# A tabulated convolution weight stored position by position, with channel and half inside, in a two-layer kernel

## The chip, the cores and the metric

One core of a Trainium2 chip runs the whole kernel. The metric is the device time of one execution in microseconds (us). Three executions of the kernel before took 5960.76, 5969.12 and 5972.48 us; the median is 5969.12.

## What is computed

The input x is 8 images of 192 channels of 128 x 128 pixels, in float32. Layer 0 is x plus a channel attention (group normalisation, 1x1 convolution, depthwise 3x3 convolution, 4 heads, projection). Layer 1, the last one, is x plus a tall depthwise convolution with a circular width. Cut to what matters:

```python
def _L1_conv_ref(X, weights, bias):          # weights: (C, 1, 1, 16)
    X_cat = jnp.concatenate([X, X[:, :, :, :-1]], axis=-1)
    idx = jnp.arange(target_width) * P // target_width   # target_width 128, P 16
    kernel = weights[:, :, :, idx]
    out = lax.conv_general_dilated(X_cat, kernel, (1, 1), 'VALID', feature_group_count=C, ...)
    return out + bias[None, :, None, None]

x = x + _L0_conv_ref(_gn(x), ...)
x = x + _L1_conv_ref(_gn(x), L1_conv_weights, L1_conv_bias)
```

So every channel of the last layer is convolved along its rows with 128 weights, circularly: 16 values, each repeated 8 times. For one channel this is a product of the image with a circulant 128 x 128 matrix of its weights.

## The kernel before, in words

**Layer 0** fills about 5230 us. It works image by image on all engines, and the change touches it only at its start. SP loads the constants (L353 to L367; N_CONST on L343 counts them, and VectorE, ScalarE, POOL and TensorE wait for all of them), then 16 copies of the depthwise weights (L369) and stores zeros to the borders of the scratch tensors (L371 to L382). VectorE makes the table of the last layer (L1164 to L1170): for each half of the channels (96 partitions) and each of two periods, it spreads the 16 weights to 128 positions in float16 (hi, L1168) and takes the rest (lo, L1169). SP waits for table_made and stores the table to wide_table in DRAM (L384 to L386), and only then loads the first rows of x for the statistics (L389 and after). POOL waits for the stored table (table_stored) before it clears borders and builds the band matrices of the depthwise convolution.

**wide_table** (L80) is [192 channels, 2 halves, 256 positions] in float16: for a channel and a half, two periods of the 128 weights.

**The last layer** (from L1501) goes through 8 groups of 24 channels (CG), and in each through the 8 images, two at a time (s = 0, 1). One group and one image is a step; there are 64. Its queues and engines:

- SP loads for each step the image of z, the output of layer 0 split in two float16 parts (load_z, L1544 to L1551): zin[:, s] is [row position, h, part, channel], one run of 12 KB per partition, so a channel's 128 columns are 48 elements apart. A load waits until TensorE is through with the step two before. The table of a group, wide[:, g % 2], is [24 channels, 2 halves, 128 positions] per partition and is loaded by load_wide (L1536 to L1542) with one DMA that has a partition step of one element: partition p gets positions p + 1 to p + 128 of the two periods. It is issued one group ahead, after the first pair of z loads of the group before.
- TensorE (L1573 to L1602) runs 5 matmuls per channel, all with a piece of zin as stationary operand: z_hi with w_hi (L1596), z_hi with w_lo (L1597), z_hi with the identity (L1598), z_lo with w_hi (L1599), z_lo with the identity (L1600). The convolution goes to one PSUM bank and the plain image to another. The table is the moving operand and is read backwards. Four channels (QUAD) share a bank, a step has 6 such quads (QUADS), and three banks of each kind rotate; a quad waits until VectorE has emptied the bank three quads before (quad_out).
- ScalarE (from L1604) scales and shifts the plain image of each channel into mixed_out (L1618), after TensorE's quad. It waits for mixed_out's slot (out_free).
- VectorE (from L1623) adds the scaled convolution (L1651), after ScalarE's quad.
- POOL (L1560 to L1571) stores mixed_out, one step at a time: it waits for the six quads of VectorE, issues the store (L1567), waits until it has landed, and frees the slot. So stores are in series.

The matmul lines that the change touches are the slices `wide[:, gs_, c, 0, ::-1]` and `wide[:, gs_, c, 1, ::-1]`, which name w_hi and w_lo.

Of the kernel before, what the change touches and what calls it, by code (L numbers as in the profile page):

```python
# [5 lines left out]
B, C, H, W = 8, 192, 128, 128  # L6
# [3 lines left out]
PIECES, PIECE = 16, 8  # L10
# [3 lines left out]
P = 128  # L14
# [3 lines left out]
HQK = 2 * HC  # L18
# [35 lines left out]
CG = 24  # L54
CGROUPS = C // CG
# [4 lines left out]
def conv_kernel(nc, x, w_qk, w_dw, masks_in, select_in, w_proj_t, temperature, wide_w, wide_t, bias,  # L60
                group_sel, ident_in, res_eye_in, out):
    f32, f16 = mybir.dt.float32, mybir.dt.float16
    ALU = mybir.AluOpType
# [4 lines left out]
    with ctx:  # L68
        def sb(name, shape, dt=f32):
            return stack[-1].enter_context(nc.sbuf_tensor(name, shape, dt))  # L70

        def sem(name):
            return ctx.enter_context(nc.semaphore(name))
# [3 lines left out]
        z_dram = nc.dram_tensor("z_scratch", [B, P, CGROUPS, H, 2, CG], f16).ap()  # L77
        yv_dram = nc.dram_tensor("yv_scratch", [B, Y_ROWS, 2, C, WP], f16).ap()
        y_dram = nc.dram_tensor("y_scratch", [Y_ROWS, 2, QK, WP], f16).ap()
        tab_dram = nc.dram_tensor("wide_table", [C, 2, 2 * W], f16).ap()  # L80


        t_mean = sb("t_mean", [P, B, GROUPS])
# [32 lines left out]
        def view(at, parts, shape, dt=f32):  # L116
            size = 4 if dt == f32 else 2
            n = 1
            for k in shape:
                n *= k  # L120
            v = space[0:parts, at // 4:(at + n * size) // 4]
            if dt != f32:
                v = v.bitcast(dt)
            names = " ".join(f"d{i}" for i in range(len(shape)))
            return v.rearrange(f"p ({names}) -> p {names}", **{f"d{i}": k for i, k in enumerate(shape)})
# [25 lines left out]
        ystage = view(13824, P, [NQ * LOAD_ROWS + LOAD_ROWS + HALF, 2, WP], f16)  # L151
        y2v = [view(24192 + s * GV * WP * 2, P, [GV, WP], f16) for s in range(2)]

        table = view(12288, HQK, [2, 2, 2 * W], f16)
        wide_tmp = view(16384, HQK, [2, PIECES])
        eye_tmp = view(17408, P, [C])
        wv_tmp = view(26112, P, [2, C])
        wcol = view(27648, P, [TG + GV, TAPS])
# [53 lines left out]
        table_made = sem("table_made")  # L212
        table_stored = sem("table_stored")
# [126 lines left out]


        PRODUCTS = [(0, 0, 0), (0, 1, 0), (1, 0, 0), (2, 0, 1), (2, 1, 1)]
        N_CONST = 13  # L343
        BELOW = Y_ROWS - H - 1
        ZERO_IN = -(-BELOW * QK * 2 * WP // (P * W))
        ZERO_STORES = 2 * (B + 1)
# [5 lines left out]
        def _(sp):  # L352
            for dst, src in (  # L353
                (gsel[:, :, :], group_sel), (ident[:, :], ident_in),
                (eye_tmp, res_eye_in),
                (temp[:, :], temperature.rearrange("(a h) -> a h", a=1).to_broadcast([HC, HEADS])),

                (stage[:, 1, 0, 0:QK], w_qk[0:CA, 0:QK]),
                (stage[0:CB, 1, 1, 0:QK], w_qk[CA:C, 0:QK]),
                (stage[CB:P, 1, 1, 0:QK], w_qk[CA:C, 0:QK]),  # L360
                (wv_tmp[:, 0, :], w_qk[0:CA, QK:3 * C]),
                (wv_tmp[0:CB, 1, :], w_qk[CA:C, QK:3 * C]),
                (wv_tmp[CB:P, 1, :], w_qk[CA:C, QK:3 * C]),
                (masks, masks_in),
                (wide_tmp[:, 0, :], wide_w[0:HQK, :]), (wide_tmp[:, 1, :], wide_w[HQK:C, :]),
            ):
                sp.dma_start(dst, src).then_inc(const_loaded, 16)  # L367
            for r in range(2 * TR):
# [12 lines left out]
                store_zeros(yv_dram[b, 0:1, :, :, :])  # L381
                store_zeros(yv_dram[b, H + 1:Y_ROWS, :, :, :])  # L382

            sp.wait_ge(table_made, 2)  # L384
            for part in range(2):
                sp.dma_start(tab_dram[part * HQK:(part + 1) * HQK, :, :], table[:, part, :, :]).then_inc(table_stored, 16)  # L386


            def load_first(j, slot):  # L389
# [234 lines left out]
        def _(pool):  # L624
# [7 lines left out]

            pool.wait_ge(const_loaded, 16 * N_CONST)
            pool.wait_ge(taps_in, 16 * 2 * TR)
# [57 lines left out]
        def _(act):  # L692
            act.wait_ge(const_loaded, 16 * N_CONST)
            nc.scalar.activation(ident16[:, :], ident[:, :], ACT.Copy)
# [173 lines left out]
        def _(pe):  # L868
# [252 lines left out]
            tbank = misc[0][:, :].bitcast(f16)  # L1121
            pe.wait_ge(const_loaded, 16 * N_CONST)
            pe.wait_ge(consts_made, 1)
# [15 lines left out]
        def _(dve):  # L1139
# [3 lines left out]
            def link(ins):  # L1143

                chain[1] += 1
                ins.then_inc(step_v, 1)
                dve.wait_ge(step_v, chain[0] + chain[1])

            dve.wait_ge(const_loaded, 16 * N_CONST)

# [10 lines left out]
                link(nc.vector.tensor_tensor(w1[:, 1, :, o0:o1], w, w1[:, 0, :, o0:o1], ALU.subtract))  # L1161
            dve.sem_inc(w1_made, 1)

            for part in range(2):  # L1164
                src = wide_tmp[:, part, :].rearrange("p (n c) -> p n c", c=1).to_broadcast([HQK, PIECES, PIECE])
                for a in range(2):
                    hi, lo = [table[:, part, s, a * W:(a + 1) * W].rearrange("p (n c) -> p n c", c=PIECE) for s in range(2)]
                    link(nc.vector.tensor_copy(hi, src))  # L1168
                    link(nc.vector.tensor_tensor(lo, src, hi, ALU.subtract))  # L1169
                dve.sem_inc(table_made, 1)  # L1170

            def stats_load(b, at):
                n, slot, j = at
# [299 lines left out]
            with dve.Fori(0, H // (FIRST_SLOTS * FIRST_ROWS)) as j:  # L1473
                for slot in range(FIRST_SLOTS):
                    dve.wait_ge(first_loaded[slot], (j + 1) * 32)
                    for half in range(FIRST_ROWS // LOAD_ROWS):
                        n = (j * FIRST_SLOTS + slot) * (FIRST_ROWS // LOAD_ROWS) + half
# [26 lines left out]
        stack.pop()  # L1504
        layer1 = ctx.enter_context(ExitStack())
        stack.append(layer1)
        wide = sb("wide", [P, 2, CG, 2, W], f16)
        zin = sb("zin", [P, 2, H, 2, CG], f16)
        mixed_out = sb("mixed_out", [P, 2, CG, W])
        shift = sb("shift", [P, B, C])  # L1510
# [9 lines left out]
        wide_in = [sem("wide_in0"), sem("wide_in1")]  # L1520
# [9 lines left out]
        @block1.sync  # L1530
        def _(sp):
            sp.dma_start(wsum_in[:, :], wide_t).then_inc(b_in, 16)
            sp.dma_start(bias_row[:, :], bias.rearrange("(a c) -> a c", a=1).to_broadcast([P, C])).then_inc(b_in, 16)
            sp.wait_ge(held_made, 1)

            def load_wide(g):  # L1536
                if g >= 2:
                    sp.wait_ge(quad_full, 2 * QUADS + (g - 1) * B * QUADS)

                sp.dma_start(wide[:, g % 2, :, :, :],  # L1540
                             bass.AP(tensor=tab_dram.tensor, offset=g * CG * 4 * W + 1,
                                     ap=[[1, P], [4 * W, CG], [2 * W, 2], [1, W]])).then_inc(wide_in[g % 2], 16)  # L1542

            def load_z(g, i):  # L1544
                for s in range(2):

                    sp.wait_ge(quad_full, (g * B + i * 2 + s) * QUADS + QUADS)
                    sp.dma_start(zin[:, s, :, :, :].rearrange("p h s c -> p (h s c)"),
                                 z_dram[bass.ds(i * 2 + s, 1), :, g, :, :, :]
                                 .rearrange("b p h s c -> p (b h s c)")).then_inc(z_in[s], 16)  # L1550

            load_wide(0)
            for g in range(CGROUPS):
                load_z(g, 0)
                if g + 1 < CGROUPS:
                    load_wide(g + 1)
                with sp.Fori(1, B // 2) as i:
                    load_z(g, i)
# [14 lines left out]
        @block1.tensor  # L1573
        def _(pe):
            pe.sem_inc(quad_full, 2 * QUADS)
            pe.wait_ge(b_in, 32)
            pe.wait_ge(held_made, 1)

            nc.tensor.matmul(psum[7][:, 0:C], held[:, :], wsum_in[:, :], start=True, stop=True).then_inc(wsum_ps, 1)
            with pe.Fori(0, CGROUPS // 2) as gp:  # L1580
                for gs_ in range(2):
                    pe.wait_ge(wide_in[gs_], (gp + 1) * 16)
                    pe.sem_inc(carried, 1)
                    with pe.Fori(0, B // 2) as i:
                        for s in range(2):
                            step = gp * (2 * B) + gs_ * B + i * 2 + s
                            pe.wait_ge(z_in[s], (gp * B + gs_ * (B // 2) + i + 1) * 16)
                            for q in range(QUADS):
                                pe.wait_ge(quad_out, step * QUADS + q + 1)
                                for k in range(QUAD):  # L1590
                                    c = q * QUAD + k
                                    z_hi, z_lo = zin[:, s, :, 0, c], zin[:, s, :, 1, c]
                                    w_hi, w_lo = wide[:, gs_, c, 0, ::-1], wide[:, gs_, c, 1, ::-1]
                                    conv = psum[q % 3][:, k * W:(k + 1) * W]
                                    res = psum[3 + q % 3][:, k * W:(k + 1) * W]
                                    nc.tensor.matmul(conv, z_hi, w_hi, start=True, stop=False, skip_group_check=True)  # L1596
                                    nc.tensor.matmul(conv, z_hi, w_lo, start=False, stop=False, skip_group_check=True)  # L1597
                                    nc.tensor.matmul(res, z_hi, ident16[:, :], start=True, stop=False, skip_group_check=True)  # L1598
                                    nc.tensor.matmul(conv, z_lo, w_hi, start=False, stop=True, skip_group_check=True)  # L1599
                                    last = nc.tensor.matmul(res, z_lo, ident16[:, :], start=False, stop=True,  # L1600
                                                            skip_group_check=True)
                                last.then_inc(quad_full, 1)  # L1602
# [101 lines left out]
```

## Time and profile before

| what | value |
|---|---|
| median of three executions | 5969.12 us |
| the profiled execution, its own time | 5974.93 us |
| its span | 5973.3 us |
| mean granted clock of TensorE | 0.952 |
| TensorE busy | 5170.1 us (87% of the span) |
| weight loads busy | 4340.5 us (73%) |
| VectorE busy | 3755.0 us (63%) |
| ScalarE busy | 2913.6 us (49%) |
| POOL busy | 1678.5 us (28%) |
| HBM traffic | 229 GB/s over the span |

The profile is one execution of the program. Busy time of an engine is time in which it had an instruction under way; matmuls overlap, so TensorE's busy time is not its rate, and the distance between the starts of two matmuls is. The granted clock is the share of TensorE's full clock (2.4 GHz) that it was given; 0.5 is 1.2 GHz. A row of the timeline gives the start, the duration, the engine, the line of the kernel, the operation, what it writes and reads, and in brackets how long the engine was idle before it and what ended that. SPq and POOL rows with DMA_DIRECT2D are issues of transfers, and their durations are those of the issue.

### The profile page before, as it was taken

What the parts mean: (1) busy time and instruction counts of PE and PEld (TensorE: products, weight loads), DVE (VectorE), ACT (ScalarE), POOL (GpSimd) and SP (SyncE); (2) the same over time, 40 slices, a digit from 0 to 9 for tenths busy, and PEclk for the clock granted to TensorE, in tenths of its full rate; (3) what the DMA queues carried; (4) which work ended last, traced back from release to release, by engine and by line L of the source; (5) the groups of instructions that cost most, each with busy time, mean ns of one, the idle gap of its engine ahead of it and who ended that gap; (6) DMA issues with size and microseconds to landing.
All of it is one profiled execution on the core that took longest, in us unless ns stands there. A gap on an engine that the chain in (4) does not pass through costs nothing. (4 is left out here: it accounts for less than half of the span.)

```text
span 5973.3 us, 264369 instructions
## 1 busy us (share of the span) xinstructions
PE 5170.1 (87%) x107186; PEld 4340.5 (73%) x107186; DVE 3755.0 (63%) x7968; ACT 2913.6 (49%) x6260; POOL 1678.5 (28%) x1682
## 2 busy tenths in 40 slices
PE   0799989888998899888989898989998899978887
PEld 0577767777777777776777677767777777867777
DVE  6665666566656766576656665666567665555655
ACT  0453445344544445344534453445444453467777
POOL 7102620064005600361017300740056003811111
PEclk9899999999999999999999999999999999988988
DMA  5898889887997899788978798889977996699998
GB/s 158 214 254 217 228 218 254 213 222 207 253 240 208 212 238 252 203 216 227 254 206 232 206 255 217 225 212 241 251 205 213 235 250 177 173 275 294 307 295 263
DMA packets 1677458, 1377.17 MB, mean 231 GB/s; under 512 B 1295776, under 2 KB 1474800, under 8 KB 1657200
## 3 DMA queue, kind: packets, MB, share of 16 engines
q1 hardware_dynamic: 1651184, 1266.80, 79.2%
q0 software_dynamic: 25600, 100.67, 5.9%
q8 instruction: 510, 8.36, 0.6%
q14 instruction: 164, 1.34, 0.1%
HBM read 819.34 MB, written 547.90 MB: 229 GB/s over the span
## 5 line engine op out<-in xcount | busy, mean ns | idle before, releaser
L895 PE MATMUL bank<-bands,space 128*128 128x48 f16 x76032 | 2120.0, 184 | 262.3 <-issue 170.3
L895 PEld LDWEIGHTS bank<-bands,space 128*128 128x128 f16 x76032 | 2058.9, 98 | 337.3 <-issue 203.5
L1233 DVE TENSOR_TENSOR space<-bank,space 128x512 f16<-128x512 f32 (+1 forms) x1280 | 810.3, 639 | 610.0 <-ACT space L719 606.4
L719 ACT ACTIVATE space<-bank 128x512 f16<-128x512 f32 (+1 forms) x1280 | 716.9, 560 | 824.8 <-PE bank L880 435.2
L735 ACT ACTIVATE rows_sp<-bank 128x384 f16<-128x384 f32 (+1 forms) x1056 | 497.6, 481 | 914.4 <-PE bank L895 910.2
L1248 DVE TENSOR_TENSOR rows_sp<-bank,rows_sp 128x384 f16<-128x384 f32 (+1 forms) x1056 | 556.4, 544 | 597.3 <-ACT rows_sp L735 590.1
L672 POOL MEMSET space<- 128x384 f32 x8 | 3.3, 418 | 2991.6 <-DVE m L1335 2991.6
L880 PE MATMUL bank<-xa_hi,w 128*128 (+1 forms) x2048 | 629.7, 389 | 100.3 <-DVE xb L1226 69.8
L1618 ACT ACTIVATE mixed_out<-bank,shift,t_sd 128x128 f32<-128x128 f32 x1536 | 556.6, 474 | 172.3 <-PE bank L1600 128.9
L880 PE MATMUL bank<-xb,w 128*128 (+1 forms) x2048 | 625.9, 388 | 3.5 <-issue 3.5
L955 PE MATMUL bank<-m,rows_sp 128*128 128x192 f16 x5120 | 590.1, 249 | 24.7 <-DVE space L1268 16.6
L1651 DVE SCALAR_TENSOR_TENSOR mixed_out<-bank,t_s,mixed_out 128x128 f32<-128x128 f32 x1536 | 432.8, 345 | 281.1 <-ACT mixed_out L1618 277.6
L663 POOL TENSOR_TENSOR sq<-space 128x384 f32<-128x384 f32 x512 | 424.8, 830 | 576.3 <-ACT space L753 531.4
L1268 DVE SCALAR_TENSOR_TENSOR space<-bank,space 128x192 f16<-128x192 f32 x1024 | 316.1, 349 | 421.2 <-ACT space L753 418.7
L666 POOL TENSOR_TENSOR space<-space,sq 128x384 f32<-128x384 f32 x512 | 516.9, 1009 | 40.2
L664 POOL TENSOR_TENSOR space<-space 128x384 f32<-128x384 f32 x512 | 518.2, 1012 | 0.0
L1596 PE MATMUL bank<-wide,zin 128*128 128x128 f16 x1536 | 379.9, 247 | 141.9 <-DVE mixed_out L1651 129.6
L749 ACT ACTIVATE space<-bank 128x384 f16<-128x384 f32 x512 | 251.9, 492 | 472.0 <-DMA z_scratch<-space 255.4
L742 ACT ACTIVATE rows_sp<-bank 128x384 f16<-128x384 f32 (+1 forms) x528 | 254.1, 483 | 383.8 <-PE bank L941 179.6
L955 PEld LDWEIGHTS bank<-m,rows_sp 128*128 128x128 f16 x5120 | 393.1, 99 | 37.1 <-issue 20.6
L880 PE MATMUL bank<-xa_lo,w 128*128 (+1 forms) x1024 | 397.9, 389 | 0.0
L880 PEld LDWEIGHTS bank<-xb,w 128*128 128x128 f16 x2048 | 204.3, 100 | 253.8 <-issue 21.8
(154 smaller groups left out, 8438.8 us busy)
## 6 DMA issues: line engine op xcount, KB each, us to landing
y_scratch<-space SPq DMA_DIRECT2D x768, 288.0 KB, 7.6
space<-y_scratch SPq DMA_DIRECT2D x176, 864.0 KB, 6.6
space<-y_scratch SPq DMA_DIRECT2D x88, 1728.0 KB, 7.8
space<-yv_scratch SPq DMA_DIRECT2D x176, 864.0 KB, 4.6
stage<-in_x SPq DMA_DIRECT2D x480, 256.0 KB, 4.2
zin<-z_scratch SPq DMA_DIRECT2D x64, 1536.0 KB, 7.7
out<-mixed_out POOLq DMA_DIRECT2D x64, 1536.0 KB, 9.1
z_scratch<-space SPq DMA_DIRECT2D x168, 576.0 KB, 5.2
```

The costliest lines, as they stand in the source:

```text
L663: nc.gpsimd.tensor_tensor(sq[:, :], zf[:, slot, :], zf[:, slot, :], ALU.mult).then_inc(pool_step, 1)
L664: nc.gpsimd.tensor_tensor(sum_z, sum_z, zf[:, slot, :], ALU.add).then_inc(pool_step, 1)
L666: nc.gpsimd.tensor_tensor(sum_q, sum_q, sq[:, :], ALU.add).then_inc(z_summed, 1)
L719: nc.scalar.activation(slab[:, :, 0, 1:1 + W], rows(bank[:, 0:nr * W]), ACT.Copy).then_inc(y_hi, 1)
L735: nc.scalar.activation(tile_out(q, 0, nr), tile_in(s, q, nr), ACT.Copy).then_inc(qk_hi, 1)
L880: last = nc.tensor.matmul(bank[:, :], w1[:, low, wblk, c0:c1], win[blk], start=k == 0, stop=k == len(PRODUCTS) - 1, skip_group_check=True)
L895: last = nc.tensor.matmul(bank[:, i * BAND:i * BAND + nr * TC], tile[:, g_in + i, dx:dx + W], bands[:, w_low, g_band + i, dx, 0:nr * TC], ...
L955: nc.tensor.matmul(out_ps, vt[:, r, blk * P:(blk + 1) * P], m16[:, low, wblk, :], start=n == 0, stop=False, skip_group_check=True)
L1233: nc.vector.tensor_tensor(slab[:, :, 1, 1:1 + W], rows(bank[:, 0:nr * W]), slab[:, :, 0, 1:1 + W], ALU.subtract).then_inc(y_split, 1)
L1248: nc.vector.tensor_tensor(tile_out(q, 1, nr), tile_in(s, q, nr), tile_out(q, 0, nr), ALU.subtract)\
L1618: last = nc.scalar.activation(mixed_out[:, s, c, :], psum[3 + q % 3][:, k * W:(k + 1) * W], ACT.Identity, scale=sd[:, c // GC:c // GC + 1] ...
L1651: last = nc.vector.scalar_tensor_tensor(mixed_out[:, s, c, :], psum[q % 3][:, k * W:(k + 1) * W], sc[:, c // GC:c // GC + 1], mixed_out[:, ...
```

## The change

The table is laid out the other way round. In DRAM it is now [group, 256 positions, 24 channels, 2 halves]; in SBUF a group's table is [128 positions, 24 channels, 2 halves] per partition, so that partition p gets one contiguous run of 128 x 24 x 2 float16 numbers (12 KB), which begins 96 bytes after that of partition p - 1. The moving operand of the three table matmuls is now every 48th element, backwards. The constant wide_w comes from the host with each of the 16 weights already repeated 8 times and positions first (128 x 192 instead of 192 x 16, one DMA instead of two), VectorE makes the table with two operations in place of eight (hi and lo interleaved), and the store writes runs of 24 x 2 numbers, once for each of the two periods.

```diff
--- before.py
+++ after.py
@@ -77,7 +77,7 @@
         z_dram = nc.dram_tensor("z_scratch", [B, P, CGROUPS, H, 2, CG], f16).ap()
         yv_dram = nc.dram_tensor("yv_scratch", [B, Y_ROWS, 2, C, WP], f16).ap()
         y_dram = nc.dram_tensor("y_scratch", [Y_ROWS, 2, QK, WP], f16).ap()
-        tab_dram = nc.dram_tensor("wide_table", [C, 2, 2 * W], f16).ap()
+        tab_dram = nc.dram_tensor("wide_table", [CGROUPS, 2 * W, CG, 2], f16).ap()
 
 
         t_mean = sb("t_mean", [P, B, GROUPS])
@@ -151,8 +151,8 @@
         ystage = view(13824, P, [NQ * LOAD_ROWS + LOAD_ROWS + HALF, 2, WP], f16)
         y2v = [view(24192 + s * GV * WP * 2, P, [GV, WP], f16) for s in range(2)]
 
-        table = view(12288, HQK, [2, 2, 2 * W], f16)
-        wide_tmp = view(16384, HQK, [2, PIECES])
+        table = view(12288, P, [C, 2], f16)
+        wide_tmp = view(16384, P, [C])
         eye_tmp = view(17408, P, [C])
         wv_tmp = view(26112, P, [2, C])
         wcol = view(27648, P, [TG + GV, TAPS])
@@ -340,7 +340,7 @@
 
 
         PRODUCTS = [(0, 0, 0), (0, 1, 0), (1, 0, 0), (2, 0, 1), (2, 1, 1)]
-        N_CONST = 13
+        N_CONST = 12
         BELOW = Y_ROWS - H - 1
         ZERO_IN = -(-BELOW * QK * 2 * WP // (P * W))
         ZERO_STORES = 2 * (B + 1)
@@ -362,7 +362,7 @@
                 (wv_tmp[0:CB, 1, :], w_qk[CA:C, QK:3 * C]),
                 (wv_tmp[CB:P, 1, :], w_qk[CA:C, QK:3 * C]),
                 (masks, masks_in),
-                (wide_tmp[:, 0, :], wide_w[0:HQK, :]), (wide_tmp[:, 1, :], wide_w[HQK:C, :]),
+                (wide_tmp, wide_w),
             ):
                 sp.dma_start(dst, src).then_inc(const_loaded, 16)
             for r in range(2 * TR):
@@ -381,9 +381,10 @@
                 store_zeros(yv_dram[b, 0:1, :, :, :])
                 store_zeros(yv_dram[b, H + 1:Y_ROWS, :, :, :])
 
-            sp.wait_ge(table_made, 2)
+            sp.wait_ge(table_made, 1)
             for part in range(2):
-                sp.dma_start(tab_dram[part * HQK:(part + 1) * HQK, :, :], table[:, part, :, :]).then_inc(table_stored, 16)
+                sp.dma_start(tab_dram[:, part * W:(part + 1) * W, :, :].rearrange("g p c s -> p g (c s)"),
+                             table.rearrange("p (g c) s -> p g (c s)", c=CG)).then_inc(table_stored, 16)
 
 
             def load_first(j, slot):
@@ -1161,13 +1162,9 @@
                 link(nc.vector.tensor_tensor(w1[:, 1, :, o0:o1], w, w1[:, 0, :, o0:o1], ALU.subtract))
             dve.sem_inc(w1_made, 1)
 
-            for part in range(2):
-                src = wide_tmp[:, part, :].rearrange("p (n c) -> p n c", c=1).to_broadcast([HQK, PIECES, PIECE])
-                for a in range(2):
-                    hi, lo = [table[:, part, s, a * W:(a + 1) * W].rearrange("p (n c) -> p n c", c=PIECE) for s in range(2)]
-                    link(nc.vector.tensor_copy(hi, src))
-                    link(nc.vector.tensor_tensor(lo, src, hi, ALU.subtract))
-                dve.sem_inc(table_made, 1)
+            link(nc.vector.tensor_copy(table[:, :, 0], wide_tmp))
+            link(nc.vector.tensor_tensor(table[:, :, 1], wide_tmp, table[:, :, 0], ALU.subtract))
+            dve.sem_inc(table_made, 1)
 
             def stats_load(b, at):
                 n, slot, j = at
@@ -1504,7 +1501,7 @@
         stack.pop()
         layer1 = ctx.enter_context(ExitStack())
         stack.append(layer1)
-        wide = sb("wide", [P, 2, CG, 2, W], f16)
+        wide = sb("wide", [P, 2, W, CG, 2], f16)
         zin = sb("zin", [P, 2, H, 2, CG], f16)
         mixed_out = sb("mixed_out", [P, 2, CG, W])
         shift = sb("shift", [P, B, C])
@@ -1537,9 +1534,9 @@
                 if g >= 2:
                     sp.wait_ge(quad_full, 2 * QUADS + (g - 1) * B * QUADS)
 
-                sp.dma_start(wide[:, g % 2, :, :, :],
-                             bass.AP(tensor=tab_dram.tensor, offset=g * CG * 4 * W + 1,
-                                     ap=[[1, P], [4 * W, CG], [2 * W, 2], [1, W]])).then_inc(wide_in[g % 2], 16)
+                sp.dma_start(wide[:, g % 2, :, :, :].rearrange("p w c s -> p (w c s)"),
+                             bass.AP(tensor=tab_dram.tensor, offset=(g * 2 * W + 1) * CG * 2,
+                                     ap=[[CG * 2, P], [1, W * CG * 2]])).then_inc(wide_in[g % 2], 16)
 
             def load_z(g, i):
                 for s in range(2):
@@ -1590,7 +1587,7 @@
                                 for k in range(QUAD):
                                     c = q * QUAD + k
                                     z_hi, z_lo = zin[:, s, :, 0, c], zin[:, s, :, 1, c]
-                                    w_hi, w_lo = wide[:, gs_, c, 0, ::-1], wide[:, gs_, c, 1, ::-1]
+                                    w_hi, w_lo = wide[:, gs_, ::-1, c, 0], wide[:, gs_, ::-1, c, 1]
                                     conv = psum[q % 3][:, k * W:(k + 1) * W]
                                     res = psum[3 + q % 3][:, k * W:(k + 1) * W]
                                     nc.tensor.matmul(conv, z_hi, w_hi, start=True, stop=False, skip_group_check=True)
@@ -1688,7 +1685,7 @@
         "w_dw": np.concatenate([w_dw[order].reshape(TC, TG * TAPS), w_dw[2 * C:].reshape(TC, GV * TAPS)], axis=1),
         "masks": masks, "select": select,
         "w_proj_t": a["L0_conv_w_proj"].T, "temperature": a["L0_conv_temperature"].reshape(HEADS),
-        "wide_w": wide, "wide_t": wide.T, "bias": a["L1_conv_bias"],
+        "wide_w": np.repeat(wide.T, PIECE, axis=0), "wide_t": wide.T, "bias": a["L1_conv_bias"],
         "group_sel": group_sel,
         "ident": np.eye(P, dtype=np.float32),
         "res_eye": np.float32(UP ** 2) * np.concatenate([np.eye(CA, dtype=np.float32),
```

## Rows read from the trace of the kernel before

**Rows 1.** Timeline of TensorE; start, duration (us), line, operation, count of rows merged.

```profile
core 0 of [0], span 5973.3 us
...
5217.25 0.50 PE L941 MATMUL bank<-ident,rows_sp 128*128 128x128 f16 x6
...
5248.97 0.33 PE L1596 MATMUL bank<-wide,zin 128*128 128x128 f16 x1 [9.92 <-DMA zin<-z_scratch]
...
5251.02 0.31 PE L1600 MATMUL bank<-ident,zin 128*128 128x128 f16 x1
...
5300.48 0.23 PE L1597 MATMUL bank<-wide,zin 128*128 128x128 f16 x1
...
5302.94 0.23 PE L1600 MATMUL bank<-ident,zin 128*128 128x128 f16 x1
...
5959.52 0.23 PE L1600 MATMUL bank<-ident,zin 128*128 128x128 f16 x1
```

**Rows 2.** Stretches of the last layer; last columns: granted clock, DMA share, GB/s.

```profile
5263.00:5334.00 71.00, 58.07 (x843) 56.13 (x841) 47.34 (x168) 58.88 (x166) 10.13 (x7) 1.00 0.96 306
5684.00:5775.00 91.00, 72.27 (x955) 70.01 (x954) 53.93 (x192) 69.46 (x193) 10.81 (x9) 0.89 0.92 291
```

**Rows 3.** Groups by line, 5230 us to the end; busy us, mean ns, idle before.

```profile
L1618 ACT ACTIVATE mixed_out<-bank,shift,t_sd 128x128 f32<-128x128 f32 x1536 | 556.6, 474 | 172.3 <-PE bank L1600 128.9 <-POOLq L1570 41.4 <-issue 0.7
```

**Rows 4.** Timeline of POOL in the last layer: issues of the stores.

```profile
5263.07 1.59 POOL L1567 DMA_DIRECT2D out<-mixed_out  x1 [28.83 <-DVE mixed_out L1651]
...
5334.01 1.42 POOL L1567 DMA_DIRECT2D out<-mixed_out  x1 [8.36 <-DVE mixed_out L1651]
5346.82 1.42 POOL L1567 DMA_DIRECT2D out<-mixed_out  x1 [11.38 <-issue]
...
5963.76 1.43 POOL L1567 DMA_DIRECT2D out<-mixed_out  x1 [7.81 <-DMA out<-mixed_out]
```

**Rows 5.** Waits from 5230 us on; total us, times, longest us.

```profile
POOL out L1567 <- DVE mixed_out L1651: 348.8, 33, 28.8
...
PE bank L1596 <- DVE mixed_out L1651: 129.6, 114, 5.7
...
PE bank L1596 <- DMA zin<-z_scratch: 11.3, 3, 9.9
```

**Rows 6.** DMA issues; count, KB each, median us from issue to landing.

```profile
zin<-z_scratch SPq DMA_DIRECT2D x64, 1536.0 KB, 7.7
...
wide<-wide_table SPq DMA_DIRECT2D x8, 1536.0 KB, 18.3
```

**Rows 7.** Stretches in the opening of the last layer.

```profile
5240.00:5242.00 2.00, 0.00 (x0) 0.00 (x0) 1.83 (x6) 0.00 (x0) 0.00 (x0) 0.50 1.34 218
5246.00:5248.00 2.00, 0.00 (x0) 0.00 (x0) 1.83 (x6) 0.00 (x0) 0.00 (x0) 0.50 1.04 442
```

**Rows 8.** Timeline of SP's queue: the table's store and a table load.

```profile
28.69 1.62 SPq L386 DMA_DIRECT2D wide_table<-space  x2
30.35 47.85 SPq L392 DMA_DIRECT2D xa_lo<-in_x  x32
...
5330.66 1.13 SPq L1540 DMA_DIRECT2D wide<-wide_table  x1
```

**Rows 9.** Timeline of VectorE and TensorE in layer 0's start.

```profile
37.87 0.70 DVE L1479 BATCH_NORM_STATS2 stats<-xa_lo 128x512 f32 x1 [20.35 <-DMA xa_lo<-in_x]
...
185.94 4.24 PE L895 MATMUL bank<-bands,space 128*128 128x48 f16 x122 [10.33 <-DMA space<-y_scratch]
```

**Rows 10.** Weight loads by line and shape; busy us, mean ns.

```profile
L1598 PEld LDWEIGHTS bank<-ident,zin 128*128 128x128 f16 x1536 | 237.6, 155 | 0.0
...
L941 PEld LDWEIGHTS bank<-ident,rows_sp 128*128 128x128 f16 x3072 | 188.6, 99 | 194.0 <-DVE rows_sp L1254 89.8 <-DVE rows_sp L1259 71.6 <-issue 2.4
...
L884 PEld LDWEIGHTS bank<-xa_hi,w 128*64 128x64 f16 x1024 | 37.1, 111 | 54.0 <-issue 35.2
...
L913 PEld LDWEIGHTS bank<-rows_sp 128*96 128x96 f16 x4096 | 351.0, 123 | 42.4 <-issue 13.7
```

## The prediction

> **What bounds the kernel now.** I read first where the change can act. The span is 5973.3 us, and the last layer, which alone reads the weight table, runs from the first convolution matmul at 5248.97 us to the end [rows 1]. Ahead of it is layer 0, where the diff touches only the making and storing of the table.
>
> The last layer is 64 steps (8 channel groups, 8 images each). The stretches say what is full: from 5263 to 5334 us, in the first group, the DMA engines are at a share of 0.96 and TensorE's granted clock is 1.00; from 5684 to 5775 us the share is 0.92 and the clock 0.89 [rows 2]. A step costs ScalarE 8.7 us (556.6 us over 64) [rows 3], VectorE less. TensorE has 120 matmuls per step. At the full clock they start 64.7 ns apart (39 starts from 5300.48 to 5302.94 us [rows 1]), so it needs 7.8 us. The stores say how long a step lasts: in the first group 7 steps in 70.94 us (5263.07 to 5334.01), 10.13 us each; over all 63 intervals (to 5963.76) 11.12 us each [rows 4]. A store is issued only when the one before has landed. The waits agree: POOL waits 348.8 us for VectorE's results, TensorE 129.6 us for VectorE to free a bank and only 11.3 us for z [rows 5]. So no engine is full; DMA traffic, the chain of stores and short half-clock stretches of TensorE (2.4 GHz falls to 1.2 after it has stood waiting) share the bound. TensorE has 11.1 - 7.8 = 3.3 us of slack per step: that is the cover which the change spends.
>
> **The table load.** It moves 1536 KB, 8 times, and lands after 18.3 us, a z load of the same size after 7.7 us [rows 6]. Each of 128 partitions takes 24 x 2 runs of 256 bytes, 6144 pieces; after the change 128 pieces of 12 KB, as a z load has. In the opening of the layer, with nothing else under way, the queue moves 218 GB/s while the table is in flight and 442 GB/s once z is [rows 7]: 1.57 MB take 7.2 us in the one form and 3.6 in the other. The first table load is in front of the first z load on SP's queue, and TensorE waits for that z, so 3.6 us come straight off. The seven others share the DMA engines with stores and z loads; after the one issued at 5330.66 us [rows 8] the next stores are 12.8 us apart (5334.01 to 5346.82) instead of 10.1 [rows 4]. They would give back 7 x 3.6 = 25 us at most, and nothing once TensorE is slower than the transfers.
>
> **The start.** VectorE's eight table operations become two, and it stands idle behind them for 20.35 us, until 37.87 us [rows 9], so this is nothing. The loaded constant grows from 12 to 96 KB: 0.2 us at 442 GB/s, and one issue fewer makes up for that. The table's store turns from 192 pieces of 1 KB into 2048 of 96 bytes. It costs SP 1.62 us of issue now and stands ahead of the first loads of x at 30.35 us [rows 8], and POOL's band building waits for it. The nearest row for many small pieces is the table load, 7.2 us for 6144, so 2048 take 2.4 us, in place of well under one. I take +2 us (bounds 0 and +4). It stays on the path: VectorE's statistics wait for x, and TensorE's first tap matmul, at 185.94 us [rows 9], for the chain that starts with them. Net with the first load: -1.6 us, and the first matmul of the last layer starts at 5247.4 us.
>
> **The moving operand.** This term decides. Three of the five matmuls of each channel (L1596, L1597, L1599) read the table as moving operand; its neighbouring columns are 2 bytes apart now (backwards) and 96 bytes afterwards. The two identity matmuls keep adjacent columns. No moving operand in this trace has such a step, so I bound it. Low end: no cost, 64.7 ns. High end, from the stationary side, where zin has exactly this step of 96 bytes already: a weight load takes 155 ns against 99 for adjacent columns [rows 10], and the matmuls start 64.7 ns apart, against 56 for six with all operands adjacent ((0.50 - 0.22) / 5 [rows 1]). How many columns are fetched in that time? A load of 64 columns takes 111 ns and one of 96 takes 123, so 0.375 ns per column and a fixed 87 ns; by that 128 would take 135, yet they take 99 [rows 10], so a load of 128 fetches about four columns side by side. With the step each of the four streams takes 64.7 / 32 = 2.02 ns per column (from the gaps) or (155 - 87) / 32 = 2.1 ns (from the durations). A moving operand feeds its columns one after the other: 128 x 2.02 = 259 ns per matmul. Between the ends stands half the rate; a half-clock stretch shows what that gives, 108 ns (19 gaps from 5248.97 to 5251.02 us [rows 1]).
>
> I take the high end, 259 ns, because it comes from the only rows in which TensorE reads with this very step, and there each fetch is slowed about fivefold. Per channel 3 x 259 + 2 x 64.7 = 906 ns; per step x 24 = 21.7 us; x 64 = 1392 us. The point of balance is where a step reaches 11.1 us: (462.5 - 129.4) / 3 = 111 ns; above it TensorE is the bound, and every further nanosecond costs 72 x 64 ns = 4.6 us.
>
> The Trainium skill, page "SBUF — State Buffer", section "Specifications (TRN2)", says that a line of SBUF is 16 bytes, that full bandwidth needs at least two hits per line, and that each cross to a new line pays a penalty. By that rule, the trace agrees on the stationary side. [...]
>
> **Sum.** 5247.4 + 1392 + 13.8 us of tail (last matmul at 5959.52 us, end at 5973.3 [rows 1]) = 6653 us of span. The profiled execution took 5974.9 us, 1.6 over its span and 5.8 over the median of the three runs, 5969.1. So 6653 + 1.6 - 5.8 = **6649 us**, 11% slower. Its own range: 200 to 280 ns per stepped matmul, 6380 to 6745 us.
>
> **Rivals.** First, the step is free: the four streams of a weight load have slowed one another, each fetch costs 64.7 / 128 = 0.5 ns, and a lone stream keeps its pace. For it: matmuls behind a stepped weight load lose only 9 ns. Against: the load itself is 56 ns longer. Then TensorE keeps its slack and the transfers decide: 64 x 10.13 = 648 us, plus 7 table loads of 1.57 MB at the 306 GB/s of the first group [rows 2], 36 us: 5247.4 + 648 + 36 + 13.8 = 5945, by the same correction 5941 us, 0.5% faster. If the half-clock stretches stay, most of this is lost and it is no change.
>
> Second, half the rate, 108 ns. Per channel 324 + 129 = 453 ns, per step 10.9 us. TensorE is the bound by a hair, without waits and so without half clock, and the stores (10.1 us) just fit: 5247.4 + 696 + 13.8 = 5957, so 5953 us, 0.3% faster. It stands 3 ns from the point of balance: some more and it is no change, 8 ns more and it is slower. For it: a fetch that yields one column where it yielded two is the plainest loss; against it, the stationary side loses more than half.
>
> Third, the load does not become what the diff says: 12 KB runs are cut into small pieces again, because the source rows overlap from partition to partition. That costs 3.6 us at the front and up to 25 us in the two rivals above, and otherwise nothing in the forecast, where a step of 21.7 us hides a load of 18.3.
>
> **How the numbers follow.** I give the forecast 0.52, the free step 0.24, half the rate 0.24; the third rival goes with any of them and moves none across a bound by itself. A measurement of this kernel tells about 0.2% (12 us) from no change. The free step is faster in 0.19 and no change in 0.05; half the rate is faster in 0.14, no change in 0.07, slower in 0.03. Together: faster 0.33, same 0.12, slower 0.55. The cases lie on both sides, so the range reaches from just under the rivals to the top of the forecast: 5938 to 6730 us.
>
> **What would show it.** Right: L1596, L1597 and L1599 hold the next matmul back by about 259 ns, L1598 and L1600 by some 65; stores 21.7 us apart in every group; TensorE's granted clock 1.00 through the layer, its waits for VectorE near zero; ScalarE waiting for L1600; the DMA share near half; table loads landing in under 8 us; the first tap matmul within 4 us of 185.94. Wrong: gaps of 65 ns with stores 10 to 11 us apart (first rival), or 108 ns with stores 10.9 us apart (second); a table load still taking 18 us (third). If the gaps were about 259 ns and the total still far from 6649, something beside TensorE's rate moved.

## The result and the profile after

The kernel after takes 6683.2 us (median of 4 executions, 6679.5 to 6683.8) against 5964.9 (median of 4) for the kernel before: 1.1202 times as long, 95% interval 1.1186 to 1.1217. The forecast was 6649.

The profiled execution has a span of 6682.1 us, 708.8 more than before. Up to the first convolution matmul it has lost 5.1 us, from there to the last one 704.2 (1414.8 us instead of 710.5), and the tail is 0.5 shorter. So the place was the forecast one. Rows of the timeline of TensorE in the kernel after, one channel and the first matmul of the next, then the first and last matmul of the layer (L1593, L1594 and L1596 read the table, L1595 and L1597 the identity):

```profile
5254.03 0.44 PE L1593 MATMUL bank<-wide,zin 128*128 128x128 f16 x1 [7.21 <-DMA zin<-z_scratch]
...
5900.66 0.43 PE L1593 MATMUL bank<-wide,zin 128*128 128x128 f16 x1
5900.91 0.44 PE L1594 MATMUL bank<-wide,zin 128*128 128x128 f16 x1
5901.16 0.29 PE L1595 MATMUL bank<-ident,zin 128*128 128x128 f16 x1
5901.25 0.43 PE L1596 MATMUL bank<-wide,zin 128*128 128x128 f16 x1
5901.50 0.29 PE L1597 MATMUL bank<-ident,zin 128*128 128x128 f16 x1
5901.59 0.43 PE L1593 MATMUL bank<-wide,zin 128*128 128x128 f16 x1
...
6668.79 0.29 PE L1597 MATMUL bank<-ident,zin 128*128 128x128 f16 x1
```

Read the starts: 0.25 us behind each table matmul, 0.09 behind an identity matmul, where [rows 1] had 0.065 behind either. The medians over all 1536 of each line are 250, 251, 86, 250 and 84 ns, 921 ns per channel; x 24 = 22.1 us per step. The stores of the timeline of POOL say the same, 63 intervals in 1392.57 us:

```profile
5280.03 1.58 POOL L1564 DMA_DIRECT2D out<-mixed_out  x1 [38.75 <-DVE mixed_out L1648]
...
6672.60 1.43 POOL L1564 DMA_DIRECT2D out<-mixed_out  x1 [20.67 <-DVE mixed_out L1648]
```

The waits of the last layer, against [rows 5]; TensorE's own wait for VectorE has gone from the list, and the other engines wait for TensorE, directly or through one another:

```profile
POOL out L1564 <- DVE mixed_out L1648: 1341.7, 64, 38.8
DVE mixed_out L1648 <- ACT mixed_out L1615: 982.7, 384, 3.4
ACT mixed_out L1615 <- PE bank L1597: 853.6, 384, 18.5
```

The stretches, against [rows 2] and [rows 7]. Busy all the time, TensorE was granted half its clock (column 0.50), here and in the whole layer; the DMA share is 0.49. The second row is the opening, with the table's new load under way:

```profile
5900.00:6000.00 100.00, 100.00 (x544) 70.39 (x543) 30.40 (x108) 41.28 (x111) 5.99 (x5) 0.50 0.49 160
...
5247.00:5249.00 2.00, 0.00 (x0) 0.00 (x0) 1.83 (x6) 0.00 (x0) 0.00 (x0) 0.50 1.01 430
```

The DMA issues, against [rows 6]:

```profile
zin<-z_scratch SPq DMA_DIRECT2D x64, 1536.0 KB, 6.1
...
wide<-wide_table SPq DMA_DIRECT2D x8, 1536.0 KB, 10.8
```

And the start, SP's queue against [rows 8] and TensorE against [rows 9]:

```profile
28.24 1.89 SPq L386 DMA_DIRECT2D wide_table<-space  x2
30.17 29.96 SPq L393 DMA_DIRECT2D xa_lo<-in_x  x21
```

```profile
186.44 3.73 PE L896 MATMUL bank<-bands,space 128*128 128x48 f16 x98 [10.06 <-DMA space<-y_scratch]
```

### The profile page after: what moved, and what is told of

It is laid out like the page before. It is cut to its first block and busy times, and to the rows that moved or that the text cites. A ratio compares the mean times of both kernels' runs of the same rounds, so it can differ in the third digit from the quotient of the medians.

```text
span 6682.1 us, 264361 instructions
## 1 busy us (share of the span) xinstructions
PE 6018.7 (90%) x107186; PEld 4779.4 (72%) x107186; DVE 3757.2 (56%) x7962; ACT 2933.1 (44%) x6260; POOL 1676.1 (25%) x1682
## 5 line engine op out<-in xcount | busy, mean ns | idle before, releaser
L1615 ACT ACTIVATE mixed_out<-bank,shift,t_sd 128x128 f32<-128x128 f32 x1536 | 577.3, 456 | 853.6 <-PE bank L1597 853.6
L736 ACT ACTIVATE rows_sp<-bank 128x384 f16<-128x384 f32 (+1 forms) x1056 | 496.2, 480 | 901.9 <-PE bank L896 890.5
L1593 PE MATMUL bank<-wide,zin 128*128 128x128 f16 x1536 | 663.8, 432 | 7.2 <-DMA zin<-z_scratch 7.2
L1594 PE MATMUL bank<-wide,zin 128*128 128x128 f16 x1536 | 667.4, 434 | 0.0
L1596 PE MATMUL bank<-wide,zin 128*128 128x128 f16 x1536 | 664.3, 432 | 0.0
L1595 PE MATMUL bank<-ident,zin 128*128 128x128 f16 x1536 | 446.7, 291 | 0.0
L1597 PE MATMUL bank<-ident,zin 128*128 128x128 f16 x1536 | 444.0, 289 | 0.0
```

Of the source, the lines that this page charges most:

```text
L1615: last = nc.scalar.activation(mixed_out[:, s, c, :], psum[3 + q % 3][:, k * W:(k + 1) * W], ACT.Identity, scale=sd[:, c // GC:c // GC + 1] ...
```

## The experiments

In several kernels the table matmuls read the table's buffer with a chosen step, whatever numbers then lie there; their last layer computes no convolution, but has the same number, shape and order of instructions. The helper, with k the step in elements:

```diff
+table_flat = wide[:, gs_, :, :, :].rearrange("p c s w -> p (c s w)")
+def stepped(at, k):
+    n = at // k * 128 * k
+    return table_flat[:, n:n + 128 * k].rearrange("p (w k) -> p w k", k=k)[:, ::-1, at % k]
-w_hi, w_lo = wide[:, gs_, c, 0, ::-1], wide[:, gs_, c, 1, ::-1]
+w_hi, w_lo, w_hi2 = stepped(2 * c, K1), stepped(2 * c + 1, K2), stepped(2 * c, K3)
```

w_hi2 takes the place of w_hi in the third table matmul, z_lo with w_hi. One table for these kernels, with the kernels before and after: the time from the start of each of the five matmuls to the next start, median over the 1536 of its line, and what clock was granted through the last layer.

| kernel | steps | clock | behind the five matmuls, ns | per channel, ns |
|---|---|---|---|---|
| before | 1, 1, 1 | 1.0, with drops | 66, 65, 65, 66, 65 | 327 |
| one of three | 1, 48, 1 | 1.0 | 66, 228, 80, 55, 70 | 499 |
| steps 2, 4, 8 | 2, 4, 8 | 1.0 | 60, 102, 78, 214, 78 | 532 |
| two of three | 48, 48, 1 | 0.5 | 249, 252, 86, 107, 107 | 801 |
| steps 12, 16, 24 | 12, 16, 24 | 0.5 | 232, 240, 83, 266, 87 | 908 |
| step alone | 48, 48, 48 | 0.5 | 250, 251, 85, 250, 85 | 921 |
| after | 48, 48, 48 | 0.5 | 250, 251, 86, 250, 84 | 921 |
| after, adjacent stationary | 48, 48, 48 | 0.5 | 249, 251, 86, 249, 84 | 919 |

The six variants in this table stand on one execution each, the kernels that have an interval behind their ratio on 12.

**The step alone**, K = 48, 48, 48 in the kernel before, with its own table and load.

> The kernel before with its own table and its small-run load, but the three table matmuls read every 48th element backwards (other numbers of the table; the convolution is not computed). Theory: all of the loss is here: 250 ns behind each table matmul, 85 ns behind each identity matmul, stores 22.1 us apart, 6680 to 6690 us. Rival: where the table lies or how it is loaded matters too, then it stays more than 20 us away from that.

6672.9 us, one execution. The step by itself brings the whole loss: from the first to the last matmul of the layer it is 1418.6 us, against 1414.8 in the kernel after. The 7 to 17 us that are missing to the expected band lie ahead of the layer (its first matmul starts at 5239.4 us instead of 5254.0), and are within what executions of the kernel before differ by (5937 to 5987 us over all comparisons).

**The load alone**, table and load of the kernel after, K = 1, 1, 1.

> The kernel after with its table in the new layout and its 12 KB load, but the three table matmuls read adjacent columns (so they multiply by other numbers of the table, and the last layer's convolution is not computed). Theory: the step alone makes the loss and the load by itself is a small gain. Then the starts behind the table matmuls are 65 ns apart, stores about 10.1 to 11 us apart, the table load lands in some 9 to 12 us, and the whole takes 5930 to 5960 us, at best 28 us under the kernel before. Rival: the load in one run per partition costs something itself (it competes with stores), then over 5975.

5975.2 us, 1.0029 times the kernel before (1.0014 to 1.0045, 5957.0 us in this comparison). The rival holds, its bound of 5975 us just reached and the interval clear of 1: the load that lands sooner (11.6 us instead of 18.3) costs time. Its stores in the timeline of POOL, about the start of the third group:

```profile
5399.19 1.42 POOL L1564 DMA_DIRECT2D out<-mixed_out  x1 [9.17 <-issue]
5409.44 1.43 POOL L1564 DMA_DIRECT2D out<-mixed_out  x1 [8.83 <-DVE mixed_out L1652]
5427.06 1.42 POOL L1564 DMA_DIRECT2D out<-mixed_out  x1 [16.19 <-issue]
5438.85 1.42 POOL L1564 DMA_DIRECT2D out<-mixed_out  x1 [10.38 <-DVE mixed_out L1652]
```

The table load was issued at 5405.87 us, and the store that began at 5409.44 landed only after 16.1 us, so that the next one was 17.6 us behind it. So it goes after each of the five last loads, with intervals of 16.4 to 17.9 us; after the one before them it is 13.5. In the kernel before the longest is 14.9, after the load issued at 5330.66 us:

```profile
5346.82 1.42 POOL L1567 DMA_DIRECT2D out<-mixed_out  x1 [11.38 <-issue]
5361.67 1.42 POOL L1567 DMA_DIRECT2D out<-mixed_out  x1 [13.43 <-DMA out<-mixed_out]
```

**The load alone, spread.** Four DMAs of 32 positions in place of one; load_z issues one of them behind each of its z loads:

```diff
-load_z(g, 0)
-if g + 1 < CGROUPS:
-    load_wide(g + 1)
-with sp.Fori(1, B // 2) as i:
-    load_z(g, i)
+load_z(g, 0)
+for i in range(1, B // 2):
+    load_z(g, i, g + 1 if g + 1 < CGROUPS and i < 3 else None)
```

> The kernel with the load alone (table and 12 KB runs of the kernel after, adjacent columns in the table matmuls, so the convolution is not computed), with the load of the next group cut into four DMAs of 32 positions (3 KB runs), one behind each z load of the second and third pair. Theory: the load alone lost 0.3% because 1.5 MB in 12 KB pieces come in one lump beside a store, whose successor is then 16 to 18 us away at the start of a group; cut up, no interval is above some 13 us, and the total is 10 to 30 us below the load alone, at 5940 to 5955 us, 0.1 to 0.4% faster than before. Rival: the large pieces themselves hold the stores back, wherever they stand; then it stays at the time of the load alone, 0.2 to 0.4% slower than before.

5951.0 us, 0.9979 (0.9962 to 0.9996). The same bytes in runs of 3 KB, moved in four parts, no longer lose. So the loss comes from the way the load moves, one lump of 12 KB pieces, and not from its bytes. The edit both cuts the lump and shortens the pieces; which of the two did it is not separated by this run. In the one trace of each, the layer takes 687.7 us from its first matmul to its last, against 718.0 with the load in one lump and 710.5 in the kernel before. All but one of the intervals between stores are under 12.4 us; one of 13.6 stands against the expected 13.

**The kernel before, spread** (full computation; runs of 256 bytes, six DMAs of four channels by the same edit).

> The full computation and the layout of before; only the table load of the next group is cut into six DMAs of four channels, one behind each z load of the second to fourth pair of images. Theory: the load costs something only because it comes in one lump beside a store and a z load, so without the lump the intervals at the start of each group (12.8 and 14.9 us in one case) go to 10 to 11 us, and 10 to 20 us are saved. Rival: the bytes cost the same wherever they move, and the total stays within 10 us of before.

5945.6 us, 0.9973 (0.9955 to 0.9991): the saving is 16 us in the medians, and the longest interval between two stores is 12.5 us, no longer 14.9. Here the pieces have kept their 256 bytes, so this saving does come from cutting up the lump.

**Pairs** (full computation; only the two halves inside, a step of 2 elements, runs of 512 bytes, one DMA):

```diff
-tab_dram = nc.dram_tensor("wide_table", [C, 2, 2 * W], f16).ap()
+tab_dram = nc.dram_tensor("wide_table", [C, 2 * W, 2], f16).ap()
-wide = sb("wide", [P, 2, CG, 2, W], f16)
+wide = sb("wide", [P, 2, CG, W, 2], f16)
-bass.AP(tensor=tab_dram.tensor, offset=g * CG * 4 * W + 1, ap=[[1, P], [4 * W, CG], [2 * W, 2], [1, W]])
+bass.AP(tensor=tab_dram.tensor, offset=g * CG * 4 * W + 2, ap=[[2, P], [4 * W, CG], [1, 2 * W]])
-w_hi, w_lo = wide[:, gs_, c, 0, ::-1], wide[:, gs_, c, 1, ::-1]
+w_hi, w_lo = wide[:, gs_, c, ::-1, 0], wide[:, gs_, c, ::-1, 1]
```

> The full computation with a milder layout: the table lies channel by channel with the two halves inside, position by position, so that a run of a partition is 512 bytes (3072 pieces instead of 6144) and the moving operand has a step of 2 elements, 4 bytes. A step of 2 cost nothing in the kernel with steps of 2, 4 and 8 (60 ns behind it). Theory: the step is free, all gaps 65 ns, and the load lands sooner (12 to 15 us instead of 18). What the total does is open: if a shorter load helps, 5 to 20 us less than before; if, as in the kernel with the load alone, a load that moves in fewer, larger pieces takes its share away from the store beside it, 0 to 20 us more.

5944.4 us, 0.9971 (0.9955 to 0.9987), 17 us less in the medians. The five gaps are 70, 65, 61, 69 and 62 ns, 327 per channel, so the step of 2 is free. The load lands after 17.0 us, not the expected 12 to 15. It comes in one lump still, and the kernel gains as much as with the load cut up; the longest interval between two stores is 13.0 us. What makes it gain is not shown.

**Pairs, spread** (both edits).

> Both: layout in pairs with runs of 512 bytes, and the load in six DMAs. If the lump was what hurt, it is at least as fast as the kernel before with the six DMAs, 10 to 25 us under before. If the bytes cost the same wherever they move, within 10 us of before.

5946.8 us, 0.9967 (0.9946 to 0.9988). The two edits do not add up; these three kernels are 0.3% faster than the kernel before, well ahead of the kernel after, and cannot be told from one another.

**One of three**, K = 1, 48, 1, in the kernel before.

> The kernel before, but only the product of z's high part with the table's low part (L1597 before) reads every 48th element; the other four matmuls of a channel read adjacent columns (the convolution is not computed). It asks whether 250 ns is a fetch time or a matter of the clock, which was granted at half all through the last layer of the kernel after. Fetch theory: 250 ns behind this one at either clock and 65 ns (full) or up to 107 ns (half) behind the others, so 250 + 4 x 65 = 510 ns per channel, 12.2 us per step, about 6040 us; at half clock 250 + 3 x 107 + 85 = 656 ns, 15.7 us per step, about 6270 us. Clock theory (the fetch is half the rate, 107 ns at full clock, and the half clock doubles it): if the clock stays full, 107 + 4 x 65 = 367 ns per channel, 8.8 us per step, and no loss.

6025.3 us at the full clock. The gap is 228 ns instead of the expected 250, so a fetch time it is: the clock theory expected 107. Its rows in the timeline:

```profile
5600.23 0.23 PE L1600 MATMUL bank<-wide,zin 128*128 128x128 f16 x1
5600.30 0.41 PE L1601 MATMUL bank<-wide,zin 128*128 128x128 f16 x1
5600.53 0.24 PE L1602 MATMUL bank<-ident,zin 128*128 128x128 f16 x1
5600.61 0.22 PE L1603 MATMUL bank<-wide,zin 128*128 128x128 f16 x1
```

The gap of a line takes in some of its neighbours' work, so the sum is the better measure. One stepped matmul adds 499 - 5 x 64.7 = 176 ns, which makes it 240; at half clock two add (801 - 5 x 106.7) / 2 = 134 each, which makes 240 again, and three 129 each, 236. Some 240 ns for 128 columns, 1.87 ns each, at either clock; at the full clock that is worked out from one stepped matmul per channel.

**Steps 2, 4 and 8.**

> The kernel before, but its three table matmuls read with steps of 2, 4 and 8 elements (4, 8 and 16 bytes: L1596 by 2, L1597 by 4, L1599 by 8), so that the time behind each can be read by its line (the convolution is not computed). Theory that every fetch of a new 16-byte line costs 1.95 ns in a lone stream: 8 elements 250 ns, 4 elements 125 ns (two columns to a line), 2 elements 65 ns (four to a line). Rival: whatever is not adjacent is fetched one by one: 250 ns for all three. Second rival: what counts is the length of the whole run or a clash at 96 bytes, and all three stay at 65 ns.

60, 102 and 214 ns, total 6075.9 us. Both rivals fall. From one column per 16 bytes to two the gap halves, and with four it is that of adjacent columns. 102 and 214 are 18 and 14% under the expected 125 and 250; part of the rest stands behind the identity matmuls, 78 ns instead of 65. Rows of the timeline, one channel (L1600 step 2, L1601 step 4, L1603 step 8):

```profile
5600.24 0.22 PE L1600 MATMUL bank<-wide,zin 128*128 128x128 f16 x1
5600.30 0.28 PE L1601 MATMUL bank<-wide,zin 128*128 128x128 f16 x1
5600.40 0.24 PE L1602 MATMUL bank<-ident,zin 128*128 128x128 f16 x1
5600.48 0.39 PE L1603 MATMUL bank<-wide,zin 128*128 128x128 f16 x1
5600.69 0.24 PE L1604 MATMUL bank<-ident,zin 128*128 128x128 f16 x1
```

**Steps 12, 16 and 24.**

> The kernel before with steps of 12, 16 and 24 elements (24, 32 and 48 bytes: L1596 by 12, L1597 by 16, L1599 by 24; the convolution is not computed). Theory that a fetch from a new 16-byte line is what costs: all three behave like 8 and 48 elements, 214 to 228 ns at the full clock, 240 to 255 at half, no further rise with the step, and a total near step alone (6550 to 6690 us). Rival: the cost goes on rising with the distance, so 12 is clearly below 24, and 24 below 48.

232, 240 and 266 ns at half clock, 6645.0 us. Beyond 16 bytes the cost is nearly flat and does not go on rising with the distance: 24 elements cost more than 48. Why 24 lies 11 ns above the expected band is not settled.

**Two of three**, K = 48, 48, 1.

> The kernel before with a step of 48 elements in two of the three table matmuls (L1596 and L1597 before), adjacent columns in the third (the convolution is not computed). With one of three the clock stayed full and the gap was 228 ns; with three it was half throughout and 250 ns. If the clock is full: 2 x 228 + 2 x 80 + 60 = about 670 ns per channel, 16.1 us per step, about 6290 us. If it is half: 2 x 250 + 85 + 2 x 107 = about 800 ns, 19.2 us per step, about 6490 us. It shows on which side the drop of the clock lies, and what that drop costs.

6486.2 us, half clock throughout: the second branch, to 4 us. TensorE has no wait in these stretches, and the clock is half all the same:

```profile
6000.00:6100.00 100.00, 100.00 (x627) 76.29 (x626) 35.14 (x125) 46.62 (x124) 7.10 (x5) 0.50 0.58 180
```

In one of three it has none either, and the clock is full:

```profile
5720.00:5820.00 100.00, 100.00 (x1002) 84.83 (x1001) 56.34 (x200) 75.32 (x201) 11.38 (x8) 1.00 0.86 274
```

**After, with adjacent stationary columns** (z_hi and z_lo are 128 neighbouring columns of zin, so neither part of the last layer is computed).

```diff
-z_hi, z_lo = zin[:, s, :, 0, c], zin[:, s, :, 1, c]
+z_flat = zin[:, s, :, :, :].rearrange("p h s c -> p (h s c)")
+z_hi, z_lo = z_flat[:, 2 * c * P:(2 * c + 1) * P], z_flat[:, (2 * c + 1) * P:(2 * c + 2) * P]
```

> The kernel after, but the stationary operands are 128 adjacent columns of zin instead of every 48th (other numbers, so neither part of the last layer is computed). It asks whether the stepped fetches of the two operands slow one another. Theory that each stream has its own limit: weight loads fall from 153 to 98 ns, the gap behind a table matmul stays at 250 ns (or 228, if the clock is full), the whole stays within 1% of after. Rival, a shared port: the gap falls well below 228 ns, and the step below 20 us.

6677.7 us, gaps as in the kernel after: at the half clock, the stepped fetch of the stationary operand is no part of the 250 ns. The weight loads fell less than expected, from 147 to 165 ns of mean duration to 128 to 147, and not to 98. The 98 had been read at the full clock, and these loads ran at half and behind slow matmuls; which of the two keeps them long is not shown.

## Why the prediction was right, and where not

**The bound moved as forecast.** The 3.3 us of slack per step were spent and TensorE set the pace alone: its waits for VectorE are gone, ScalarE waits 853.6 us for its last matmul, the DMA share is 0.49, table loads hide.

**The moving operand.** Forecast 259 ns, taken from the stationary side. Measured 250 behind a table matmul and 240 by the sums, so the term was 4 to 8% too large. Its mechanism held: a moving operand whose columns lie 96 bytes apart is fetched column by column at a pace of its own, 1.87 ns each against the forecast 2.02. The free step and half the rate are refuted by one of three (228 ns at full clock) and by the 214 ns behind a step of 8. How the 259 was come by is less sure than how well it fits. That the 64.7 ns between matmuls in [rows 1] are set by the stepped weight load was not tested at the full clock, and that a weight load really runs as four streams was only argued, from loads of 64, 96 and 128 columns. The Trainium skill, page "TensorE: Matmul & The Clock Gate", section "Weight-path perf modes — Fast Weight Load (FWL) and DoubleRow", says that a load of 128 columns of a type other than float32 goes in four chunks of 32; the trace agrees, with 99 ns for 128 columns against 123 for 96 [rows 10].

**The clock, the step that failed.** I wrote that the granted clock would be 1.00, since TensorE would never wait. It was 0.50 through the whole layer, and behind the identity matmuls it is 86 and 84 ns instead of 65. One of three and steps 2, 4, 8 (499 and 532 ns per channel) kept the full clock, two of three and all slower ones (801 and more) had half, with TensorE recorded as busy 100% in all of them: never having to wait did not keep the clock up where the matmuls were held back by their fetch. The runs show that it is so, not why. At the full clock a channel of the kernel after would take 3 x 240 + 2 x 64.7 = 849 ns instead of 921; 72 ns x 1536 channels = 110 us of the 704 are the clock's. That sum is argued from the rows at both clocks, since no run had three stepped matmuls at the full clock. That the total came within 34 us is luck in part: this missing 72 ns and the 3 x 19 ns that 259 stands above 240 nearly cancel; what they leave is 15 ns per channel, 23 us. Of the other 11, 6.6 us are the later start of the layer (5254.0 instead of 5247.4), and 5.3 us the step from the span to the median, which was taken as -4.2 us and is +1.1 in the kernel after, less 0.5 us of tail.

**The load.** Its terms were wrong in both places. At the front 3.6 us were forecast; from issue of the table load to the first convolution matmul it is 12.1 us (5241.95 to 5254.03) against 14.1, so 2.0; the table load lands after 8.2 us instead of 10.2. For the seven others I gave up to 25 us back in the rivals, and the first rival's time was 5941 us; the load alone, which is that rival played out, took 5975 and lost 0.3%. Its landing time, 11.6 us for 18.3, is not what it costs: 12 KB pieces in one lump delay the store beside them, and stores in series are on the path here. It fell away in the total only because steps of 22.1 us hide it. It lands after 10.8 us, not under 8. The third rival is out: the queue moved 430 GB/s with the table in flight, and its packets in the trace have 12,288 bytes, where those of the kernel before have 256.

**The start.** +2 us forecast, +0.5 found at the first tap matmul (186.44 against 185.94 us), which says little: kernels with the same layer 0 as before had that matmul anywhere from 181.9 to 186.2 us. The 7 us by which the last layer began later (5241.09 against 5234.06 us) cannot be told as an effect of the change either: kernels with the layer 0 of before began it anywhere from 5222 to 5234 us, those with the layer 0 of after from 5221 to 5251 us.

The rule of the Trainium skill's page "SBUF — State Buffer", section "Specifications (TRN2)", gave the right sign. It asks for at least two hits per 16-byte line for full bandwidth, and here two are not enough: with a step of 4 elements there are two columns to a line, and the gap is 102 ns instead of 65. Four to a line (a step of 2) were free.

## What to carry to other kernels

A layout that makes a DMA run longer can be paid for by whoever reads the result column by column: before a moving operand gets a step, count how many columns fall into 16 bytes (four or more cost nothing here, two 102 ns, one 214 to 266 ns for 128 columns against 65). An unmeasured access can be priced from the other operand of the same engine with the same step (259 ns for 240 here, by an argument that was not tested by itself). Price the clock as well, since TensorE had only half of it in every kernel where two or three of the five matmuls read one column per 16 bytes, though it was never idle. A load that is off the path should be judged by what it delays: here cutting it up gained 16 us in the kernel before, and making it land sooner in 12 KB pieces lost 18.

## What the runs showed that was not expected

TensorE was granted 1.2 GHz for 1.4 ms on end while its records show it busy without a gap. A table load that lands sooner made the kernel slower where TensorE had slack. And of two DMA streams side by side, the one in pieces of 12 KB held the other back more: five stores took 14.9 to 16.4 us to land beside it, where beside pieces of 256 bytes one took 14.0 and all others 12.4 or less. A milder layout, with only the two halves inside, cost TensorE nothing and made the kernel 0.3% faster.
